# Half-array expert sums on two banks, a shared bank for tokens and channels, and five tiles' odd rows copied by ScalarE and weighted by GpSimd

### What does this kernel compute?

```python
x = x + conv_sweeps(_ln_c(x))
t = _to_tokens(x)
u = _ln_t(t)                                    # layer norm of each token
router_probs = softmax(u @ router_w + router_b)
top_p, top_i = top_k(router_probs, 2);  top_p /= top_p.sum(-1)
expert_out = einsum('bnd,edc->bnec', u, expert_w) + expert_b
t = t + einsum('bnk,bnkc->bnc', top_p, take_along_axis(expert_out, top_i))
```

### Which lines change?

Eight of the 13 tiles leave their odd tokens to ScalarE, where seven did. In three (9, 11, 12) it weights them as before, with eight instructions. In five (0, 6, 7, 8, 10) it copies them plainly with one instruction of 512 elements; GpSimd multiplies them by their gates in SBUF and doesn't add the experts in pairs, and TensorE adds all eight experts instead of four. Every sum is taken by two half-array transposes, of 64 partitions and 64 columns each, into two banks, one for even and one for odd rows. `tokens` and `channels` share one bank where each had its own. Six gate buffers serve where four did, the sums come three tiles behind instead of two, and the steps of the next region's preparation follow tables.

```diff
+        spare = sb("spare", [P, 3 * 2 * NC])
+        sq, lnv, rstd = (spare[:, 2 * NC * k:2 * NC * (k + 1)].rearrange("p (b n) -> p b n", b=2) for k in range(3))
+        gated = [scratch[:, 0:E * P], scratch[:, E * P:2 * E * P], late[:, 0:E * P], more[:, :],
+                 spare[:, 0:E * P], spare[:, E * P:2 * E * P]]
...
-        CT, TB = 4, 5
-        LOG, SUM = 6, 7
+        SUMS, LOG, CTB = [4, 5], 6, 7
...
-        ACT_TILES = (6, 7, 8, 9, 10, 11, 12)
+        ACT_TILES = (9, 11, 12)
+        COPY_TILES = (0, 6, 7, 8, 10)
...
-        LAG = 2
+        LAG = 3
...
-            return k % 4 if k < SEQ - 6 else (k - (SEQ - 6)) % 3
+            return k if k < 6 else (k - 6) % 5
...
+        TURN_AT = [(0, 0), (1, 1), (2, 1), (3, 1), (4, 1)]
+        COPY_AT = [(0, 0), (1, 0), (2, 1), (3, 1), (4, 1)]
+        VAR_AT = [(0, 0), (2, 0), (3, 0), (3, 2), (4, 2)]
+        INV_AT = [(2, 1), (3, 1), (4, 0), (5, 1), (6, 0)]
+        SCALE_AT = [(2, 0), (3, 0), (4, 0), (4, 0), (4, 0)]
+        BACK_AT = [(5, 1), (7, 0), (7, 1), (9, 0), (11, 0)]
+        HIGH_AT = [(6, 0), (6, 1), (8, 0), (8, 1), (10, 1)]
+        LOW_AT = [(5, 2), (7, 0), (7, 2), (9, 0), (11, 0)]
+        STEP_AT = [(6, 2), (7, 1), (7, 1), (8, 0), (8, 0), (8, 1), (9, 0), (10, 0), (10, 2), (11, 0), (11, 0), (11, 1), (11, 1), (12, 0), (12, 1), (12, 1), (12, 2)]
+        EXP_AT = (10, 1)
...
             def pair_sums(j, slot, p):
...
+                if p in COPY_TILES:
+                    odd = buf[:, :, C:P]
+                    scl = gate[slot][:, 2 * p + 1].unsqueeze(2).to_broadcast([P, E, C])
+                    nc.gpsimd.tensor_tensor(odd, odd, scl, ALU.mult).then_inc(s_ps, 1)
+                    return
                 nc.gpsimd.tensor_tensor(buf[:, 0:4], buf[:, 0:4], buf[:, 4:8], ALU.add).then_inc(s_ps, 1)
...
             def gate_odd(j, slot, p):
...
+                if p in COPY_TILES:
+                    src = twin[(TILES * slot + p) % 2][:, 1, :].rearrange("p (e c) -> p e c", e=E)
+                    act.activation(stage(slot, p)[:, :, C:P], src, ACT.Copy).then_inc(s_ga, 1)
+                    return
...
             def add_out(j, g):
...
+                if hi < TILES:
+                    dst = flat(j)[:, lo * TN:hi * TN].rearrange("p (t r n) -> p r t n", r=2, n=C)
+                    src = twin[SUMS[0] // 2][:, :, 0:(hi - lo) * C].rearrange("p r (t n) -> p r t n", n=C)
+                    nc.vector.tensor_tensor(dst, src, dst, ALU.add).then_inc(s_o, 1)
+                else:
+                    dst = flat(j)[:, REG - TAIL:REG]
+                    nc.vector.tensor_tensor(dst, banks[SUMS[1]][:, 0:TAIL], dst, ALU.add).then_inc(s_o, 1)
...
             def sum_experts(j, slot, p):
...
-                at = (p % QUAD) * TN
-                for e in range(E // 2):
-                    last = mm(banks[SUM][:, at:at + TN], stage(slot, p)[:, e], ident[:, :],
-                              start=e == 0, stop=e == E // 2 - 1, is_transpose=True)
+                col, count = (p % QUAD) * C, E if p in COPY_TILES else E // 2
+                for e in range(count):
+                    for r in range(2):
+                        half = slice(r * C, (r + 1) * C)
+                        last = mm(banks[SUMS[r]][:, col:col + C], stage(slot, p)[half, e], ident[half, half],
+                                  start=e == 0, stop=e == count - 1, is_transpose=True)
```

More of the change, by code:

```diff
@@ L78, in metaformer_kernel @@
         sq_parts = parts[:, 2 * 2 * TOKS - 2 * 2 * NC:].rearrange("p (b l n) -> p b l n", b=2, l=2)
-        gated = [scratch[:, 0:E * P], scratch[:, E * P:2 * E * P], late[:, 0:E * P], more[:, :]]
-        gated = [g.rearrange("p (e m) -> p e m", e=E) for g in gated]
         early = act_buf[:, (HP - 8) * REG:(HP - 8) * REG + 3 * 4 * NC].rearrange("p (k b n) -> p k b n", k=3, b=4)
         kbuf = sb("kbuf", [P, G, HP, BG])
-        sq = sb("sq", [P, 2, NC])
-        lnv = sb("lnv", [P, 2, NC])
-        rstd = sb("rstd", [P, 2, NC])
+        spare = sb("spare", [P, 3 * 2 * NC])
+        sq, lnv, rstd = (spare[:, 2 * NC * k:2 * NC * (k + 1)].rearrange("p (b n) -> p b n", b=2) for k in range(3))
+        gated = [scratch[:, 0:E * P], scratch[:, E * P:2 * E * P], late[:, 0:E * P], more[:, :],
+                 spare[:, 0:E * P], spare[:, E * P:2 * E * P]]
+        gated = [g.rearrange("p (e m) -> p e m", e=E) for g in gated]
         ident = sb("ident", [P, P])
@@ L109, in metaformer_kernel @@
         FRONT = CH + 2
-        CT, TB = 4, 5
-        LOG, SUM = 6, 7
+        SUMS, LOG, CTB = [4, 5], 6, 7
         PREP = [6, 7]
-        FILL_CT, FILL_TB = [4, 0, 1, 2, 3], [5, 7, 5, 7, 5]
-        ACT_TILES = (6, 7, 8, 9, 10, 11, 12)
+        FILL_CT, FILL_TB = [7, 0, 1, 2, 3], [4, 5, 7, 4, 5]
+        ACT_TILES = (9, 11, 12)
+        COPY_TILES = (0, 6, 7, 8, 10)
         TERMS = [(0, 0), (0, 1), (1, 0)]
-        LAG = 2
+        LAG = 3
         SEQ = 2 * TILES
@@ L122, in act_gates @@
         def act_gates(j, p):
-            return len(ACT_TILES) * j + sum(a <= p for a in ACT_TILES)
+            tiles = ACT_TILES + COPY_TILES
+            return len(tiles) * j + sum(a <= p for a in tiles)
         bias_row = banks[LOG][:, 2 * NSM + 3 * NG:2 * NSM + 3 * NG + E]
@@ L139, in stage_age @@
             k = TILES * slot + p
-            return next(d for d in range(1, SEQ) if stage_of(k - d) == stage_of(k))
+            return next(d for d in range(1, SEQ + 1) if stage_of(k - d) == stage_of(k))
         def tiles_of(c):
@@ L153, in metaformer_kernel, with at @@
         EX_STEP = 12
-        STEP_AT = [(6, 2), (7, 0), (7, 1), (7, 2), (8, 0), (8, 1), (8, 2), (9, 0), (9, 2), (10, 0), (10, 1), (10, 2),
-                   (11, 0), (11, 1), (11, 2), (12, 0), (12, 1)]
-        EXP_TILE = STEP_AT[GAP_STEP - 1][0] + 1
+        TURN_AT = [(0, 0), (1, 1), (2, 1), (3, 1), (4, 1)]
[8 more added lines that the diff above has]
+        EXP_AT = (10, 1)
+        def at(table, p, place):
+            return [c for c, when in enumerate(table) if when == (p, place)]
         s_wd = sem("s_wd")
@@ L318, in pair_sums @@
                 pool.wait_ge(s_g, TILES * j + p + 1)
-                if p in ACT_TILES:
+                if p in ACT_TILES + COPY_TILES:
                     pool.wait_ge(s_ga, act_gates(j, p))
                 buf = stage(slot, p)
+                if p in COPY_TILES:
[3 more added lines that the diff above has]
+                    return
                 nc.gpsimd.tensor_tensor(buf[:, 0:4], buf[:, 0:4], buf[:, 4:8], ALU.add).then_inc(s_ps, 1)
@@ L339, in region @@
                 for p in range(TILES):
-                    if now is not None and 2 <= p < NCK + 2:
-                        scale_tokens(now, 1 - slot, p - 2)
-                    pair_sums(j, slot, p)
+                    for place in range(2):
+                        if place == 1:
+                            pair_sums(j, slot, p)
+                        if now is not None:
+                            for c in at(SCALE_AT, p, place):
+                                scale_tokens(now, 1 - slot, c)
             for c in range(NCK):
@@ L462, in _, with copy_tokens @@
                 copy_back(u, u)
-            def copy_tokens(j, slot, c, bank=CT):
+            def copy_tokens(j, slot, c, bank=CTB):
                 n, b, k = NCK * j + c, (slot + c) % 2, len(tiles_of(c))
@@ L483, in inv_std_tokens, with first_part @@
                 act.activation(stat[:, 2, b, 0:2 * k], stat[:, 1, b, 0:2 * k], ACT.Exp, scale=-0.5).then_inc(s_r2, 1)
-            def first_part(j, slot, c, bank=TB):
+            def first_part(j, slot, c, bank=CTB):
                 n, k = NCK * j + c, len(tiles_of(c))
@@ L512, in region @@
                 for p in range(TILES):
[L513 to L523, removed]
+                    for place in range(2):
+                        if place == 1 and p in ACT_TILES + COPY_TILES:
+                            gate_odd(j, slot, p)
+                        if now is not None:
+                            if EXP_AT == (p, place):
+                                exponential(now)
+                            for c in at(HIGH_AT, p, place):
+                                first_part(now, 1 - slot, c)
+                            for c in at(INV_AT, p, place):
+                                inv_std_tokens(now, 1 - slot, c)
+                            for c in at(COPY_AT, p, place):
+                                copy_tokens(now, 1 - slot, c)
             for c in range(NCK + 2):
@@ L725, in square_sums, with second_part @@
                                         AX.X, ALU.add).then_inc(s_vr, 1)
-            def second_part(j, slot, c, bank=TB):
+            def second_part(j, slot, c, bank=CTB):
                 n, k = NCK * j + c, len(tiles_of(c))
@@ L765, in softmax_steps, with softmax @@
                 ]
[L767 to L778, removed]
+            def softmax(j, slot, k):
+                if k == 0:
+                    dve.wait_ge(s_xn2, NCK * (j + 1))
```

(60 more changed lines are left out.)

### Where does the old version spend its time?

One profiled execution on the slowest core, in us unless ns is written; L12 is line 12 of the kernel. 1 busy time (PEld: TensorE's weight loads), 2 busy tenths in 40 slices (PEclk: granted clock), 3 DMA queues, 4 the chain that ended last, 5 costly groups with the idle time before them and its releaser, 6 DMA issues.

```text
span 1406.0 us, 30169 instructions
## 1 busy us (share of the span) xinstructions
PE 1345.1 (96%) x9344; PEld 1180.1 (84%) x9344; DVE 854.8 (61%) x1786; ACT 670.4 (48%) x2169; POOL 625.9 (45%) x752
## 2 busy tenths in 40 slices
PE   6899999999998999999999999979999999999997
PEld 5899999999998999999999999956666666666664
DVE  4788888755555222222222222269989989889896
ACT  5576777533434222222100000048778778778775
POOL 3566666100000000000144444457787887887886
PEclk9999999999999999999999999989999999999999
DMA  4112121100000000000011111100010100100101
GB/s 146 48 47 70 47 70 47 43 0 0 0 0 0 0 0 0 0 0 0 21 63 63 63 63 63 42 1 25 30 42 24 47 25 24 48 24 24 48 24 48
DMA packets 15372, 46.68 MB, mean 33 GB/s; under 512 B 2912, under 2 KB 2912, under 8 KB 15328
## 3 DMA queue, kind: packets, MB, share of 16 engines
q1 hardware_dynamic: 15184, 45.76, 9.3%
q10 hardware_dynamic: 144, 0.33, 0.1%
HBM read 31.33 MB, written 14.75 MB: 33 GB/s over the span
## 4 chain that ended last, share of the span: by engine, by line
PE 85%; DVE 6%; ACT 4%; issue 3%; POOL 1%; DMA 0%; DVEq 0%; POOLq 0%; ACTq 0%
PE twin L951 33%; PE twin L868 26%; PE twin L1007 9%; PE twin L1019 6%; PE twin L974 5%; PE twin L859 2%; PE twin L853 2%; PE twin L988 2%; ACT late L506 1%; DVE parts L732 1%; DVE scratch L792 1%; ACT more L506 1%; DVE act_buf L800 1%; ACT parts L491 1%; DVE twin L750 0%
## 5 line engine op out<-in xcount | busy, mean ns | idle before, releaser
L951 PE MATMUL twin<-kbuf,late 128*128 128x136 f32 (+2 forms) x3940 | 458.2, 280 | 5.0 <-DVE kbuf L700 5.0
L951 PEld LDWEIGHTS twin<-kbuf,late 128*128 128x128 f32 x3940 | 458.0, 192 | 5.3 <-DVE kbuf L700 5.3
L868 PE MATMUL twin<-parts 128*128 128x384 f32 (+2 forms) x2070 | 392.8, 341 | 0.0
L868 PEld LDWEIGHTS twin<-parts 128*128 128x128 f32 x2070 | 371.2, 188 | 2.8 <-issue 2.5
L297 POOL TENSOR_TENSOR act_buf<-kbuf,x_in 128x144 f32 (+1 forms) x198 | 96.6, 488 | 564.8 <-DVE kbuf L706 564.8
L706 DVE SCALAR_TENSOR_TENSOR kbuf<-twin,act_buf 128x144 f32<-128x144 f32 x394 | 121.3, 308 | 337.2 <-PE twin L951 337.2
L1007 PE MATMUL twin<-em,parts 64*128 64x512 f32 x1404 | 227.7, 429 | 5.0 <-DVE scratch L792 2.7
L322 POOL TENSOR_TENSOR scratch<-scratch 128x512 f32<-128x512 f32 x126 | 160.7, 1278 | 53.7 <-ACT scratch L506 36.7
L473 ACT ACTIVATE x_in<-twin 128x384 f32<-128x384 f32 (+1 forms) x90 | 40.3, 447 | 302.0 <-PE twin L974 302.0
L1007 PEld LDWEIGHTS twin<-em,parts 64*128 64x128 f32 x1404 | 116.7, 186 | 55.0 <-issue 36.7
L459 ACT ACTIVATE act_buf<-kbuf 128x144 f32 x196 | 63.2, 323 | 167.5 <-DVE kbuf L706 167.5
(11 more groups left out here) (102 smaller groups left out, 1535.8 us busy)
## 6 DMA issues: line engine op xcount, KB each, us to landing
x_in<-x SPq DMA_DIRECT2D x36, 400.0 KB, 3.5
x_in<-x_col SPq DMA_DIRECT2D x20, 720.0 KB, 4.1
result<-act_buf SPq DMA_DIRECT2D x36, 400.0 KB, 2.8
scratch<-L_conv_w_d ACTq DMA_DIRECT2D x1, 320.0 KB, 4.7
scratch<-L_conv_w_u SPq DMA_DIRECT2D x1, 320.0 KB, 6.1
late<-L_conv_w_r SPq DMA_DIRECT2D x1, 320.0 KB, 6.4
late<-L_conv_w_l SPq DMA_DIRECT2D x1, 320.0 KB, 7.2
ew<-L_ffn_expert_w SPq DMA_DIRECT2D x2, 128.0 KB, 6.2
```

The source lines that it names most:

```text
L868: last = mm(acc[:, lo:hi], vw[:, k, wpart, si], carry[:, cpart, g, lo + s * BG:hi + s * BG], start=first and si == 0, stop=final and si == ...
L951: last = mm(banks[CONV[g]][:, lo * BG:hi * BG], hw[:, k, si], kbuf[:, g, lo + s:hi + s].rearrange("p j b -> p (j b)"), start=si == 0, stop ...
```

### What were the times without the change?

| what | us |
|---|---|
| time, median of three | 1408.58 |
| profiled execution, its own time | 1407.74 |
| its span in the trace | 1406.0 |
| first token product of two successive regions, starts | 1195.62 and 1221.61 |
| mean TensorE clock granted over the span, share of full speed | 0.99 |
| gate of one tile's odd tokens by ScalarE, eight instructions | 1.74 to 1.96 |
| ScalarE copy of 384 and of 432 elements from PSUM, each | 0.49 and 0.53 |
| GpSimd `pair_sums`, 512 elements, each | 1.28 |
| GpSimd scaling by a broadcast factor, 128 and 384 elements, each | 0.40 and 0.83 |

### Did it help?

Faster: a run takes 4.1% less time than it did.

The changed kernel takes 1351.4 us (median of four runs, 1351.12 to 1353.22) against 1408.79 us before: a ratio of 0.9592, 95% interval 0.9575 to 0.9608, so 57 us or 4.1% less. Its profiled span is 1349.6 us. Tile 5's experts of two successive regions start at 1150.10 and 1172.96 us: a region takes 22.86 us where it took 26.0, and 18 times 3.14 us is 56.5 of the 57 us.

What follows compares the result with a forecast made beforehand. TensorE was taken to bound the first five tiles, VectorE the later ones; 1.0 us early plus 0.5 and a little late, less 0.3, gave about 1.3 us per region, 18 times, 23 us: 1386 us, range 1370 to 1408.

Steps and rivals of the forecast that it cites:

- Later, VectorE with its softmax steps is the tighter one: Region's later tiles: VectorE, busy 89.9% of 26.0 us, paces them; that stretch wins 0.5 us and a little, less 0.3.
- less 0.3 for the shared bank: Tokens and channels: longer waits of their one shared bank cost perhaps 0.3 us per region.
- The early tiles, 0.2 us each, 1.0 in all: First five tiles, paced by TensorE: each wins about 0.2 us, 1.0 us in all per region.
- One tile's half gate less on VectorE, 0.54 us: VectorE gates: one tile's half gate per region is removed, saving 1.22 - 0.68 = 0.54 us.
- Half-array transposes at half the price: TensorE sums: four half-array pairs cost about half of four full transposes, 0.2 us less in eight tiles; copied tiles unchanged.
- The term of 1.7 us a region: TensorE sums: half-array transposes take 1.7 us of TensorE's work from each region.
- The rival, weight loads setting the pace at 1.1 us for sixteen: Sums in five tiles: 16 half-array loads take about 1.1 us, not 0.5, giving 1435 us; slower had chance 0.14.
- ScalarE's relief of 7 us, called slack: ScalarE loses about 7 us per region by cheaper copies and four weighted tiles fewer; it already had slack.
- Lag three and six buffers, "loosens that", unpriced: Sums three tiles behind with six gate buffers loosen the waits for ScalarE's and GpSimd's results; no size given.

### Why was the prediction wrong?

The direction was right, and so was the half price of half-array transposes; the size was not: 1386 us was forecast (1370 to 1408), 1351.4 measured. The forecast was 1.3 us a region; it became 3.14.

Main cause: most of the gain lies in the late tiles of a region, where the prediction saw nearly none, and there it is TensorE's work and waits that shrank. Split a region at its first product (experts of tile 0 before, tokens now) and at the experts of tile 5; the first number behind a window is its length, the second TensorE's busy time. Before, early tiles and late tiles:

```profile
core 0: us, PE busy (x) PEld busy (x) DVE busy (x) ACT busy (x) POOL busy (x), PEclk, DMA share, GB/s
1194.72:1205.54 10.82, 10.82 (x78) 7.95 (x77) 9.53 (x14) 6.59 (x23) 9.64 (x12) 1.00 0.20 77
1205.54:1220.70 15.16, 13.80 (x94) 8.77 (x93) 13.95 (x32) 13.11 (x61) 11.38 (x14) 1.00 0.00 0
```

After, late tiles and early tiles:

```profile
1150.10:1162.69 12.59, 12.03 (x157) 8.89 (x152) 12.32 (x28) 8.94 (x32) 10.94 (x14) 1.00 0.01 2
1162.69:1172.96 10.27, 10.27 (x115) 7.72 (x114) 9.62 (x18) 7.29 (x25) 9.12 (x10) 1.00 0.21 81
```

The late tiles take 2.57 us less, 1.8 of TensorE's work and 0.8 of its waits; the early ones take 0.55 less. The work is the half-array sums: with full-array sums put back, the kernel took 1420.6 us, 69 us more, with TensorE 98% busy. The waits are the rest of the change (copies, order, lag and buffers), and without it the freed time is not gained: half-array sums with only the shared bank took 1403.3 us, against about 1410 before. There the early tiles took 10.0 us (mean of twelve regions) and the late ones 15.8, with TensorE busy in only 12.4 of them. So before the change the late tiles were held by TensorE's work and by its waits side by side, and taking away the work alone, with the shared bank as its price, left them as long.

- **The step that failed: "Later, VectorE with its softmax steps is the tighter one".** By it the late tiles were priced as VectorE's: 0.5 us of a half gate and a little, less 0.3 for the shared bank, and what TensorE was spared there counted for nothing. Measured: 2.57 us. VectorE could keep up at the new pace: with four copied tiles it does exactly the gates that it did before, and that kernel took 1349.8 us with VectorE 98% busy. Its 90% busy share at 26.0 us a region was read as nearly full, but those same instructions fit into less than 22.8 us. Part of such a busy share is an instruction's tail that the next one covers when they follow without a gap: the same instructions were busy 23.5 us a region before and 22.3 there, and in the kernel after, an instruction follows a gate of 0.69 us 0.61 us after the gate's start.
- **The early tiles, 0.2 us each, 1.0 in all.** Measured 0.55. With sums three tiles behind, two of the five sums there are of copied tiles (0 and 10) and save nearly nothing, and each group of token products holds TensorE 0.93 us instead of 0.84.
- **One tile's half gate less on VectorE, 0.54 us.** Priced as a gain of the late stretch; next to nothing, by the run with four copied tiles, which gives VectorE this half gate back and took the same time as the change.
- **Half-array transposes at half the price.** Right in kind: sums that hold TensorE 0.53 us before hold it 0.23 to 0.27 after, and sixteen halves cost what four full ones did (0.52 us). The term of 1.7 us a region was too small: half of 0.53 us in eight tiles is 2.1 already, and TensorE's work fell by 2.3. Added up from start to start over twelve regions, the sums fell from 7.2 to 5.0 us a region and the experts from 11.9 to 11.0, while the products of `tokens` and `channels` together rose from 5.5 to 6.3.
- **The rival, weight loads setting the pace at 1.1 us for sixteen.** Refuted: the whole sum of sixteen takes 0.52 us. The Trainium skill, TensorEngine Tiling (Array Packing), section Key Properties, says that independent tiles can load weights and multiply in parallel; the trace agrees: that sum's sixteen loads of 0.14 us each are busy 0.58 us in all, and the two of a pair start within 0.01 us of each other.
- **ScalarE's relief of 7 us, called slack.** The relief is 3.8 us (20.0 to 16.2 a region): 7 us are four weighted tiles fewer, but the five copies take 3 us back. And it is no slack: without copied tiles the kernel took 1394.5 us. ScalarE's eight gates then stand in front of the tokens' way back through the shared bank (transposed on TensorE, split by ScalarE and VectorE, and only then may TensorE write the bank again), and TensorE waits up to 1.6 us for that trip; that the trip makes up all of the 43 us is not shown.
- **Lag three and six buffers, "loosens that", unpriced; the order of steps, not priced at all.** With lag two and four buffers the kernel took 1427.4 us, with the old order 1394.1 us. Undone one by one, sums, copies, order, and lag with buffers cost 69, 43, 43 and 76 us, far more in all than the 57 us gained: they are conditions of one another and their prices don't add. What the shared bank costs by itself was not tried, since the half-array sums need its place; nor was lag apart from buffers.

### What carries over to other kernels?

When an engine is busy 94% and a second 90%, don't split the region between them by busy shares: ask what the second one's instructions take when nothing keeps them waiting. Work taken from the engine that sets the pace becomes time only if its next inputs come as much earlier; look for the round trips that it will now meet (here one PSUM bank that three engines hand round) and for a long instruction group in front of them on an engine that has slack. Parts that bring half a per cent (the half-array sums with the shared bank; the order with lag, buffers and the shared bank) can bring four per cent together, so parts that condition one another are to be tried together.

### What did the runs show of the hardware?

TensorE's clock can take back what was freed. Without the copied tiles TensorE was busy 0.47 us of a stretch of 2.00, and 1 us after it had resumed the granted clock fell to 0.50, 1.2 GHz of 2.4; windows of that kernel (TensorE's busy time is the second number, its clock the third from the end):

```profile
1149.00:1151.00 2.00, 0.47 (x5) 0.03 (x2) 1.14 (x4) 2.00 (x11) 2.00 (x3) 1.00 0.00 0
1151.00:1152.00 1.00, 0.95 (x13) 0.81 (x15) 0.97 (x3) 1.00 (x6) 1.00 (x2) 0.99 0.00 0
1152.00:1155.00 3.00, 3.00 (x19) 2.07 (x19) 2.29 (x6) 2.07 (x10) 2.00 (x2) 0.50 0.00 0
```

From 1155 to 1156 us it averaged 0.80, and behind that it was 1.00 again. At the low level six expert products took 1.41 and 1.45 us, against 0.94 to 0.97 at full clock. Over windows of 100 us from 1000 to 1300 the granted clock averaged 0.97 to 0.98 without the copied tiles, 0.97 to 1.00 with half-array sums and the shared bank alone, and 0.93 to 0.95 with lag two; with the change, and with the old order, it was 1.00. So a part of what those three runs lost is the clock's, how much was not measured, and a busy share of TensorE (86 to 90% in the three) hides it, since slower products count as busy.
